# A later load of the third expert's weights, and W2 products that wait for their operand by halves

**Trace summary.** One profiled execution on the slowest core, in us unless ns is written; L12 is line 12 of the kernel. 1 busy time (PEld: TensorE's weight loads), 2 busy tenths in 40 slices (PEclk: granted clock), 3 DMA queues, 4 the chain that ended last, 5 costly groups with the idle time before them and its releaser, 6 DMA issues.

```text
span 658.0 us, 11473 instructions
## 1 busy us (share of the span) xinstructions
PE 608.9 (93%) x3472; PEld 517.5 (79%) x3473; DVE 341.6 (52%) x752; ACT 312.7 (48%) x589; POOL 147.6 (22%) x143
## 2 busy tenths in 40 slices
PE   3999999999999989899998999999999999999870
PEld 2888888887877676668776898888889888888760
DVE  3876434465646676647654333337333736376630
ACT  2667474766455465446632332345233536356520
POOL 3000000000000504127646222331332233133140
PEclk9999999999999999999999999999999999999995
DMA  8986000020003574421083112217210724466420
GB/s 283 364 315 262 0 1 1 1 96 1 1 0 96 118 170 137 143 75 49 9 241 81 17 27 33 34 20 219 32 31 17 219 36 137 102 179 192 92 32 9
DMA packets 35316, 63.74 MB, mean 97 GB/s; under 512 B 5019, under 2 KB 27165, under 8 KB 33725
## 3 DMA queue, kind: packets, MB, share of 16 engines
q1 hardware_dynamic: 26620, 52.32, 24.5%
q0 software_dynamic: 8224, 10.53, 9.8%
q10 hardware_dynamic: 432, 0.39, 0.2%
HBM read 54.02 MB, written 10.26 MB: 98 GB/s over the span
## 4 chain that ended last, share of the span: by engine, by line
PE 83%; DVE 4%; issue 3%; DMA 3%; ACT 2%; POOL 1%; SPq 0%; POOLq 0%; ACTq 0%; DVEq 0%
PE bank L1565 41%; PE bank L1434 8%; PE bank L1436 8%; PE bank L1435 8%; PE bank L1410 4%; PE bank L1614 4%; PE bank L1461 3%; DMA adj_s<-in_adj 2%; PE bank L1447 2%; PE bank L1395 2%; PE bank L1558 1%; DVE ring L925 1%; PE bank L1485 1%; POOL slot_rows L490 1%; PE bank L1459 1%
## 5 line engine op out<-in xcount | busy, mean ns | idle before, releaser
L1565 PE MATMUL bank<-ew,xeT 128*128 128x512 f32 x840 | 202.1, 395 | 3.4 <-DVE ew L1257 2.9
L1565 PEld LDWEIGHTS bank<-ew,xeT 128*128 128x128 f32 x840 | 154.7, 188 | 34.9 <-issue 2.3
L925 DVE TENSOR_TENSOR ring<-adj_s,ring 128x512 fp32r<-128x512 f32 x128 | 87.5, 688 | 78.9 <-ACT adj_s L607 43.5
L1434 PE MATMUL bank<-ring,Z 128*128 128x512 f32 x256 | 110.2, 431 | 6.3 <-DVE ring L925 6.2
L1565 PE MATMUL bank<-ew,heT 128*128 128x256 f32 x840 | 109.0, 286 | 4.7 <-DVE heT L1268 2.4
L1565 PEld LDWEIGHTS bank<-ew,heT 128*128 128x128 f32 x840 | 103.0, 191 | 6.3 <-issue 6.1
L1436 PE MATMUL bank<-ring,Z 128*128 128x512 f32 x256 | 100.9, 394 | 0.0
L1435 PE MATMUL bank<-ring,Z 128*128 128x512 f32 x256 | 100.3, 392 | 0.0
L523 POOL DMA_INDIRECT out<-y_st,idx_st x29 | 45.4, 1564 | 189.5 <-ACT y_st L758 169.3
L490 POOL DMA_INDIRECT slot_rows<-val,route x32 | 36.2, 1130 | 223.1 <-issue 219.2
L764 ACT ACTIVATE sil<-bank 128x512 f32<-128x512 f32 x58 | 34.6, 597 | 86.3 <-PE bank L1565 86.3
(11 more groups left out here) (183 smaller groups left out, 620.1 us busy)
## 6 DMA issues: line engine op xcount, KB each, us to landing
w_raw<-in_L_ffn_W SPq DMA_DIRECT2D x24, 1024.0 KB, 5.5
adj_s<-in_adj SPq DMA_DIRECT2D x12, 1024.0 KB, 6.9
adj_s<-in_adj SPq DMA_DIRECT2D x8, 512.0 KB, 7.4
x_in<-in_x SPq DMA_DIRECT2D x4, 512.0 KB, 8.5
x_res<-in_x SPq DMA_DIRECT2D x4, 512.0 KB, 3.5
out<-x SPq DMA_DIRECT2D x4, 512.0 KB, 3.8
ffn_in_rows<-x_res SPq DMA_DIRECT2D x4, 512.0 KB, 3.2
xg<-ffn_in_rows,idx POOLq DMA_INDIRECT x39, 2.9
```

Source lines behind the costliest of these rows:

```text
L925: nc.vector.tensor_tensor(lo, src, hi, ALU.subtract).then_inc(s_lo, 1)
L1434: nc.tensor.matmul(a, zh, hi, start=(jb == 0), stop=False)
L1565: last = nc.tensor.matmul(out_ap, stat[:, sl, k, :], w_at(k, wl), start=(k == k0 and sl == wl == 0), stop=(k == k1 - 1 and sl == 1))
```

**Starting point.**

| | before |
|---|---|
| time, median of 3 | 660.7 us (658.78 to 664.68) |
| the profiled execution's own time | 660.06 us |
| its span | 658.0 us |
| busy PE, PEld, DVE, ACT, POOL | 93%, 79%, 52%, 48%, 22% |
| granted TensorE clock, mean | 0.989 |
| share of PE in the chain that ended last | 83% |
| L1565, W2 products (out<-ew,heT) | x840, 109.0 us busy, 286 ns each |
| L1565, up products (out<-ew,xeT) | x840, 202.1 us busy, 395 ns each |
| loads of w_raw | x24, 1024 KB each, 5.5 us to landing (median) |

**Task.**

```python
h = relu(adj @ (layernorm(x) @ W1) + b1)
h = relu(adj @ (h @ W3) + b3)
x = x + tanh(h @ Wf + bf)

xt = layernorm(x)                              # 2048 rows, D = 256
w, idx = top_k(xt @ gate_w, 2); w = softmax(w)
comb = zeros(2048, 8).at[rows, idx].add(w)
for e in range(8):                             # H = 1024
    h = silu(xt @ EW1[e]) * (xt @ EW3[e])
    out = out + (h @ EW2[e]) * comb[:, e:e+1]
x = x + out
```

**Patch.** SyncE waits until the gathers of the main loop's first three tiles have landed (one semaphore each) before it begins the loop that loads the third and later experts. The W2 products no longer wait for both halves of heT ahead of them; within the products TensorE waits for the first half ahead of k = 0 and for the second ahead of k = 4. This wait now stands behind the branch that picks the buffer of weights. The matmuls and their order are the same.

```diff
             sp.dma_start(info[:, :, :], slots.rearrange("(q s) v -> q s v", s=P)).then_inc(s_inf, 16)
+            for u in range(YR):
+                sp.wait_ge(s_xg[u], 16)
             with sp.Fori(2, E) as r:
                 e = expert_at(bass.ds(r, 1))
                 for n in range(3):
@@
-            def down_from(buf):
+            def down_from(buf, t):
                 o = buf * EWS + 8 * H
-                three(y_p[:, 0:D], 0, KH, heT, lambda k, lo: ew[:, o + 2 * H * lo + D * k:][:, 0:D]).then_inc(s_yp, 1)
+                for k in range(KH):
+                    if k % CT == 0:
+                        pe.wait_ge(s_helo, 2 * t + k // CT + 1)
+                    for sl, wl in ((0, 0), (0, 1), (1, 0)):
+                        last = nc.tensor.matmul(y_p[:, 0:D], heT[:, sl, k, :], ew[:, o + 2 * H * wl + D * k:][:, 0:D],
+                                                start=(k == sl == wl == 0), stop=(k == KH - 1 and sl == 1))
+                last.then_inc(s_yp, 1)
@@
             def down(j, e):
                 pe.wait_ge(s_ew, 3 * e + 3)
-                pe.wait_ge(s_helo, 2 * j + 2 * EARLY + 2)
                 pe.wait_ge(s_y, j + EARLY)
                 if static(e):
-                    down_from(e % 2)
+                    down_from(e % 2, j + EARLY)
                     return
                 side = e % 2
                 for buf in range(2):
                     with nc.tensor.If(side == buf):
-                        down_from(buf)
+                        down_from(buf, j + EARLY)
@@
                 pe.wait_ge(s_ew, 3 * rank + 3)
-                pe.wait_ge(s_helo, 2 * t + 2)
                 if t >= 1:
                     pe.wait_ge(s_y, t)
                 pe.wait_ge(s_xelo, min(t + 3, EARLY))
-                down_from(rank)
+                down_from(rank, t)
```

**Forecast.** The prediction took TensorE to bound the kernel where the change acts. From 660.7 us it took 1.2 for the last tile and 0.3 for the slot lists: 659.2 us, range 656.5 to 662.5.

**Effect.** Run time stayed within half a per cent, down by 0.4%.

| | before | changed |
|---|---|---|
| median of 20 executions | 662.51 us | 660.73 us |
| ratio of the changed kernel to before, 95% interval | | 0.996 (0.9941 to 0.9978) |
| the profiled execution's own time | 660.06 us | 661.76 us |
| its span | 658.0 us | 659.7 us |
| busy PE, DVE, ACT | 93%, 52%, 48% | 93%, 52%, 47% |

The kernel became 0.4% faster, 2.6 us (1.5 to 3.9). Timed a second time, beside its two parts, the same kernel gave 0.9994 (0.9976 to 1.0012). Weighing the two by the widths of their intervals gives 0.9977 with 0.0013 to either side: 1.5 us (0.7 to 2.4). The two lie 2.3 us apart, though, more than the 1.7 us that both intervals together leave to chance, so this last interval is too narrow. One of the 20 changed executions took 1235.41 us and is left out of the ratio.

What follows compares the result with a forecast made beforehand.

Steps and rivals of the forecast that it cites:

- the last tile: TensorE's idle 2.36 us ahead of the last W2 products: starting on the first half, branch ahead of wait, saves 1.2 us.
- the slot lists: TensorE's 1.61 us wait for the lists' load ahead of the main loop: at most 0.93 us to gain, 0.3 counted.
- The rest of the loop: W2 products in all but the last tile: halves ready long before, so waiting one by one gains nothing.
- The way to a slower end: Wait inside 35 tiles' W2 products empties the array: 0.16 us each, 5.7 in all, 664.9 us; chance one in ten.
- The load's place: Third expert's load, 3 MB, started some 12 us later behind three gathers: costs nothing, weights untouched between 345 and 427 us.

Runs made afterwards that it cites:

- behind the whole stage: Kernel before, with the third expert's load started only after nine tiles' rows are gathered and the fifth early tile is added to the output; ratio 1.0011 (0.9986 to 1.0036).

**Why the prediction was right, and where a step of it was not.**

**Main cause.** The prediction said 1.5 us less, 1.2 of them from the last tile, whose W2 products no longer wait for both halves of their operand heT, and whose branch to the expert's buffer now comes ahead of the wait. The change measured 2.6 us less (1.5 to 3.9) in its first timing and 0.4 us less (1.6 less to 0.8 more) in a second one. What the traces show of it is the last tile: TensorE's idle time ahead of its W2 products is 2.32 to 2.37 us in the six traces of kernels with the old wait (for both halves, ahead of the branch) and 1.15 us in all four with the new one (by halves, behind it). The end of the kernel follows. From the start of the last tile's pair of splits on VectorE to the end of the span it is 22.7 to 22.8 us in the three of the six whose clock did not fall, and 21.6 to 21.7 us in all four with the new wait: 1.2 us less. The timings agree with it, but do not prove it by themselves: the new wait alone, without the later load, gave 0.9987 and 0.9983, together 1.0 us less (2.1 less to 0.1 more).

**Where the number was luck.** The two timings of the change, weighed together, give the 1.5 us that was predicted, but 0.3 of the prediction came from a step that failed (the slot lists, below), and what the first timing had beyond 1.2 us was found in no trace. The forecast time of 659.2 us, against 660.73 measured, also started from the median of three executions, 660.7 us; 20 gave 662.51.

**How the last tile gains: right, and now in two parts.** The prediction said that the products start when the first half is split, and that the branch to the expert's buffer runs during the wait. With the wait for both halves moved behind the branch the idle time was 1.75 us, and from the splits to the end of the span it was 22.2 us. So the branch gave 0.61 and the halves 0.60.

**A term that was left out.** In three of the six traces with the old wait the clock fell to its lower level after this idle time, and the 24 products took 4.41 to 4.62 us instead of 3.13; in the other three it did not. With the later load alone 0.61 of the clock was granted from 639 to 643 us, behind 2.32 us without a product. The Trainium skill, "TensorE: Matmul & The Clock Gate", section "Part 1: The HAM clock gate (the "warmup" mystery)", says that the array's clock is halved after idleness; the same trace agrees, with 0.50 granted from 640 to 643 us. Whether it fell differed from execution to execution: behind the same 2.36 us of idle time the products took 3.13 us in one trace and 4.62 us in another. In the five traces with 1.15 or 1.75 us of idle time it never fell. That may be the shorter wait's doing; none of five against three of six does not show it. Nor does the fall cost the kernel all that it costs the products: in the three traces it is 22.7, 23.1 and 23.7 us from the last splits to the end of the span, 0 to 0.9 us more than without it.

**What ends the kernel** is TensorE's stream of instructions, a question that the prediction did not ask. In the trace of before the last finished rows have landed at 645.7 us, but TensorE goes on with register loads and branches (which the timeline leaves out) for the tiles of its loop that hold no rows, up to 657.75, and the span ends at 658.0. The first of these register loads comes at 638.09, while the products still run until 640.26; from it to the end it is 19.9 us in the traces of both kernels. So what the products' start gains reaches the end in full, and what a slower clock takes from them later need not.

**The rest of the loop: right.** The prediction gave nothing for the other tiles, since the up products of the next tile stand between transposes and W2 products. The products there take 3.12 us before and after. The way to a slower end, a wait inside the products that empties the array at 0.16 us in each of 35 tiles, is refuted by the same number and by 109.0 us of all 840 products in both kernels.

**The slot lists: wrong.** The prediction counted 0.3 us because the third expert's load would no longer slow the load of the slot lists. That step failed: the list is not slowed. It lands 3.5 to 4.1 us after its issue with the weights' load behind it, and 3.5 to 4.3 us with the weights' load later. SyncE issues the list first. The Trainium skill, "DMA: Bandwidth & Descriptors", section "Two DMAs through the same engine are not ordered", says that the descriptors of one queue on one DMA engine start in order; the traces agree, with a list that the load behind it does not delay. And TensorE's wait of 1.61 us for the list is no fixed price: it is absent when TensorE itself comes late.

**The load's place costs and gives nothing that could be shown.** With the later load alone the kernel took 0.9976 and 0.9993 of the time, with the load behind the list 1.0016, behind the whole stage 1.0011, and with 2.5 MB more in its old place 0.9983; each interval reaches 0.23 to 0.30% to either side, and each holds 1. Between the slot lists and the main loop nothing on TensorE's path waits for these weights, and VectorE's copies of gathered rows wait for no gather there in any trace. That stretch (from the up products behind the slot lists' to the main loop's first transposes) took 28.4 us in all four traces with the load behind three gathers and 28.4 to 31.3 us in the seven others. Five of the seven took 29.2 us or more. In these five one of ScalarE's waits lasts 3.6 to 4.0 us, where its longest is 2.5 us in the other six; among them are two whose load came behind the list and behind the whole stage, so an early load is not needed for it. What lengthens that wait stays open. A gain of about 2 us from there is not excluded by the timings of the later load alone, and no run shows it.

**What the first timing had beyond the last tile** is of the size of the executions' spread. Single executions of one kernel lie from 657.9 to 664.9 us; the early tiles ahead of the slot lists shift one trace against another by up to 6.4 us (from the gate's products behind the first early tile's W2 products to the second tile's: 7.8 to 14.2 us), and in the changed kernel's own trace the way from the first tile's W2 products to the second's lost 4.95 us, as it did, or more, in three kernels with the old wait. Why the median of 20 executions gained more than the last tile stays open.

**What to carry to other kernels.**

Look for the tile that has no successor: a wait that the pipeline hides in 34 tiles is paid in full in the last one, and splitting it there costs nothing elsewhere where the semaphore is already satisfied. Where a branch does not depend on a wait ahead of it, as here, the wait can go behind it, so that the branch runs while the engine would wait anyway. Look too at which engine's instructions end the kernel: here 12.3 us lie between the landing of the last rows and the end, and TensorE's walk through tiles without rows fills them; what a shorter walk would give was not measured. Before a transfer is moved to relieve another, check in the trace that the second is slower with the first in flight than without it, and look for what waits for it on the path.

**What was not expected of the hardware.**

ScalarE's wait for TensorE's signal ended 3.7 us after the products it waited for in the changed kernel's trace (310.66, with the products at 303.83 for 3.12 us), and in the trace of before at once (307.11). The same instruction waited 1.27 to 4.96 us over the traces, with kernels whose program up to there is the same but for the waits on heT; what holds the signal back was not found.
